# Two depthwise convolution layers: the exchange of partition halves moved from a copy of the inputs to the read of PSUM

## What was changed

The tiles HS0 and HS1, their semaphores and their copies are gone. Both pairs of a duo are read where they lie. The second pair's quarters still write to the other half, so its result stands in PSUM with the halves exchanged, and VectorE reads it with two instructions of 64 partitions each, upper to lower and lower to upper. The first pair keeps one instruction of 128 partitions. The band matrices of the second channel pair are loaded in the order of the unexchanged rows.

```diff
-            def swap0(u, group, qs):
-                sp.wait_ge(lo0_ready, u * NQ + qs.stop)
-                sp.dma_start(HS0[upper, qs, :, :], HL0[lower, qs, :, 1, :]).then_inc(swapped0[group], 16)
-                sp.dma_start(HS0[lower, qs, :, :], HL0[upper, qs, :, 1, :]).then_inc(swapped0[group], 16)
-
-            def swap1(u, group, qs):
-                b = u % 2
-                sp.wait_ge(lo1_ready, u * NQ + qs.stop)
-                sp.dma_start(HS1[upper, b, qs, :, :], HL1[lower, b, qs, :, 1, :]).then_inc(swapped1[b][group], 16)
-                sp.dma_start(HS1[lower, b, qs, :, :], HL1[upper, b, qs, :, 1, :]).then_inc(swapped1[b][group], 16)
...
-                for rows, first, step in ((lower, 0, 3), (upper, 1, 1)):
+                for rows, first in ((lower, 0), (upper, 1)):
                     sp.dma_start(HK[rows, n % 2, :, 0:ROW],
                                  bass.AP(tensor=hankel_d.tensor, offset=(n * CH + first) * ROWD,
-                                         ap=[[1, H], [step * ROWD, 2], [1, ROW]])).then_inc(hankel_loaded[n % 2], 16)
+                                         ap=[[1, H], [2 * ROWD, 2], [1, ROW]])).then_inc(hankel_loaded[n % 2], 16)
...
             def evacuate(d):
                 u, q = duo(d)
                 dve.wait_ge(l0_done, d + 1)
-                dve.scalar_tensor_tensor(xduo(u, q), ps_l0[:, :, :].rearrange("p s n -> p (s n)"),
-                                         1.0 / (ACT_SCALE * L0_SCALE), xduo(u, q), ALU.mult, ALU.add)\
-                    .then_inc(x1_ready, 1)
+                v = xduo(u, q)
+                for to, rows, s in ((slice(0, P), slice(0, P), 0), (lower, upper, 1), (upper, lower, 1)):
+                    cols = slice(s * PIX, (s + 1) * PIX)
+                    ins = dve.scalar_tensor_tensor(v[to, cols], ps_l0[rows, s, :], 1.0 / (ACT_SCALE * L0_SCALE),
+                                                   v[to, cols], ALU.mult, ALU.add)
+                ins.then_inc(x1_ready, 1)
...
                 dve.wait_ge(conv_done, d + 1)
-                for s in range(2):
-                    v = xduo(u, q)[:, s * PIX:(s + 1) * PIX]
+                for to, rows, s in ((slice(0, P), slice(0, P), 0), (lower, upper, 1), (upper, lower, 1)):
+                    v = xduo(u, q)[to, s * PIX:(s + 1) * PIX]
                     n = (u // NO) * NPAIR + 2 * q + s
-                    ins = dve.scalar_tensor_tensor(v, ps_l1[d % 2][:, s, :], SCALE[:, n:n + 1], v, ALU.mult, ALU.add)
+                    ins = dve.scalar_tensor_tensor(v, ps_l1[d % 2][rows, s, :], SCALE[to, n:n + 1], v,
+                                                   ALU.mult, ALU.add)
                 ins.then_inc(out_ready, 1)
...
-                pe.wait_ge(swapped0[q // 2], 32 * (u + 1))
...
-                h, l = ((HL0[:, q, n, 0, :], HS0[:, q, n, :]) for n in range(2))
+                h, l = ((HL0[:, q, n, 0, :], HL0[:, q, n, 1, :]) for n in range(2))
...
-                pe.wait_ge(swapped1[b][(q + 1) // 2], 32 * (u // 2 + 1))
...
-                h, l = ((HL1[:, b, q, n, 0, :], HS1[:, b, q, n, :]) for n in range(2))
+                h, l = ((HL1[:, b, q, n, 0, :], HL1[:, b, q, n, 1, :]) for n in range(2))
```

More of the change, by code:

```diff
@@ L76, in conv_block_kernel @@
         HL0 = sb("HL0", [P, NQ, 2, 2, PIX], f16)
-        HS0 = sb("HS0", [P, NQ, 2, PIX], f16)
         HL1 = sb("HL1", [P, 2, NQ, 2, 2, PIX], f16)
-        HS1 = sb("HS1", [P, 2, NQ, 2, PIX], f16)
         HK = sb("HK", [P, 2, 2, (TAPS + 1) * PITCH], f16)
@@ L142, in conv_block_kernel @@
         hankel_loaded = [sem(f"hankel_loaded{n}") for n in range(2)]
-        swapped0 = [sem(f"swapped0_{n}") for n in range(2)]
-        swapped1 = [[sem(f"swapped1_{n}{m}") for m in range(2)] for n in range(2)]
         index_ready = sem("index_ready")
@@ L275, in _ @@
                 s, a = t // NQ, t % NQ
-                if a == 2:
-                    if live(s + 1):
-                        swap0(s + 1, 0, slice(0, 2))
                 if there(t - FIN):
                     store(t - FIN)
-                if a == 0:
-                    if live(s - 2):
-                        swap1(s - 2, 0, slice(0, 1))
                 if there(t + LOAD):
                     load(t + LOAD)
[L286 to L291, removed]
                 if t == START + 2:
@@ L673, in conv @@
                 for t in range(len(passes) * taps):
-                    plain, crossed, weight = passes[t // taps]
+                    first, second, weight = passes[t // taps]
                     j = (reach, *(n for n in range(taps) if n != reach))[t % taps]
@@ L678, in conv @@
                         rows, cols = slice(r * H, (r + 1) * H), slice(to * H, (to + 1) * H)
-                        v = (plain, crossed)[s][rows, :].rearrange("p (i x) -> p i x", i=NI)
+                        v = (first, second)[s][rows, :].rearrange("p (i x) -> p i x", i=NI)
                         o = ps[cols, s, :].rearrange("p (i x) -> p i x", i=NI)
```

## What the kernel has to compute

```python
# x: (32, 384, 64, 64) float32
def _gn(v, G=32, eps=1e-5):          # 32 groups of 12 channels
    g = v.reshape(B_, G, C_ // G, H_, W_)
    m = jnp.mean(g, axis=(2, 3, 4), keepdims=True)
    s = jnp.var(g, axis=(2, 3, 4), keepdims=True)
    return ((g - m) / jnp.sqrt(s + eps)).reshape(v.shape)

# layer 0: shift each channel group by a rounded offset, then a depthwise 3x3
x = x + _L0_conv_ref(_gn(x), L0_conv_offset)
# layer 1: the sum of seven depthwise convolutions (7x7, 5x3, 3x5, 7x1 on 1x7, 5x1 on 1x5) and biases
x = x + _L1_conv_ref(_gn(x), L1_conv_w77, L1_conv_b77, L1_conv_w53, L1_conv_b53, L1_conv_w35,
                     L1_conv_b35, L1_conv_w7w, L1_conv_w7h, L1_conv_w5w, L1_conv_w5h)
```

## Baseline

| | |
|---|---|
| median of three runs | 3551.16 us |
| profiled execution, its own time | 3549.22 us |
| its span in the trace | 3547.4 us |
| granted TensorE clock, mean | 0.94 |
| TensorE busy | 2806.3 us (79%) |
| VectorE busy | 2334.2 us (66%) |
| ScalarE busy | 2048.2 us (58%) |
| GpSimd busy | 1628.2 us (46%) |
| DMA engines, share of the span | 86.9% |

### One profiled run, no edit

How to read it: one execution, slowest core, us unless ns; L and a number is a source line. 1 busy time by engine, 2 the same in 40 slices (tenths; PEclk the granted TensorE clock), 3 DMA queues, 4 the chain that set the end, 5 groups by cost and what they waited for, 6 DMA issues and landing times.

```text
span 3547.4 us, 111383 instructions
## 1 busy us (share of the span) xinstructions
PE 2806.3 (79%) x47878; PEld 1696.0 (48%) x47878; DVE 2334.2 (66%) x5012; ACT 2048.2 (58%) x2951; POOL 1628.2 (46%) x777
## 2 busy tenths in 40 slices
PE   1677887887887878787788877887877888778888
PEld 0344454444554445454445444454544444445555
DVE  5666676666676666766666666666666666666774
ACT  2555655665655556665566555656655665556563
POOL 2444544444544444454445444544444444445443
PEclk9899999999999999999999999999999999999999
DMA  6798898999998888998989888999899888899985
GB/s 125 150 201 187 184 202 196 194 200 197 195 205 186 193 185 195 207 197 189 200 196 195 184 190 191 195 199 202 194 194 195 192 191 187 183 197 195 203 193 130
DMA packets 1918908, 673.35 MB, mean 190 GB/s; under 512 B 1696626, under 2 KB 1893458, under 8 KB 1918418
## 3 DMA queue, kind: packets, MB, share of 16 engines
q1 hardware_dynamic: 1918418, 666.22, 86.9%
HBM read 262.39 MB, written 202.33 MB: 131 GB/s over the span
## 4 chain that ended last, share of the span: by engine, by line
PE 29%; SPq 22%; DVE 18%; DMA 15%; ACT 6%; POOL 6%; issue 4%; DVEq 0%; POOLq 0%; ACTq 0%
DMA HS<-HL 14%; PE ps_l_a L681 10%; PE ps_l_b L681 10%; DVE BN L539 9%; SPq L207 8%; PE ps_l L681 7%; ACT N L374 5%; SPq L216 4%; SPq L228 4%; POOL HL L341 4%; DVE X L621 3%; POOL HL L336 2%; SPq L222 2%; DVE X L609 2%; ACT HL L408 1%
## 5 line engine op out<-in xcount | busy, mean ns | idle before, releaser
L374 ACT ACTIVATE N<-X,COEF 128x384 f32<-128x384 f32 x2048 | 1253.2, 694 | 347.7 <-POOL HL L336 200.0
L341 POOL TENSOR_TENSOR HL<-N,HL 128x1024 f16<-128x1024 f32 x384 | 815.7, 2139 | 1362.7 <-ACT HL L408 1362.7
L681 PE MATMUL ps_l_a<-HL,WT 64*64 64x488 f16 (+3 forms) x8064 | 972.3, 397 | 250.0 <-DMA HS<-HL 249.2
L681 PE MATMUL ps_l_b<-HL,WT 64*64 64x488 f16 (+3 forms) x8064 | 964.2, 394 | 224.4 <-DMA HS<-HL 223.7
L336 POOL TENSOR_TENSOR HL<-N,HL 128x1024 f16<-128x1024 f16 x384 | 816.9, 2134 | 535.0 <-ACT HL L393 508.5
L681 PE MATMUL ps_l_a<-HS,WT 64*64 64x488 f16 (+3 forms) x8064 | 969.6, 397 | 0.0
L539 DVE BATCH_NORM_STATS2 BN<-X 128x6 f32<-128x384 f32 x2048 | 964.7, 544 | 0.1
L681 PE MATMUL ps_l_b<-HS,WT 64*64 64x488 f16 (+3 forms) x8064 | 962.0, 395 | 0.0
L681 PE MATMUL ps_l<-HL,MY 64*64 64x504 f16 (+1 forms) x6912 | 826.1, 380 | 40.2 <-DVE X L609 21.2
L681 PEld LDWEIGHTS ps_l_a<-HL,WT 64*64 64x64 f16 x8064 | 557.3, 113 | 620.6 <-issue 354.4
L681 PEld LDWEIGHTS ps_l_b<-HL,WT 64*64 64x64 f16 x8064 | 556.4, 113 | 592.9 <-issue 332.0
(11 more groups left out here) (84 smaller groups left out, 773.0 us busy)
## 6 DMA issues: line engine op xcount, KB each, us to landing
X<-in_x_dram SPq DMA_DIRECT2D x768, 256.0 KB, 4.8
out_dram<-X SPq DMA_DIRECT2D x768, 256.0 KB, 4.3
HS<-HL SPq DMA_DIRECT2D x512, 256.0 KB, 5.4
HS<-HL SPq DMA_DIRECT2D x512, 128.0 KB, 3.8
HK<-hankel_scratch SPq DMA_DIRECT2D x192, 261.0 KB, 5.4
HM<-shift_scratch SPq DMA_DIRECT2D x64, 144.0 KB, 4.3
hankel_scratch<-N SPq DMA_DIRECT2D x1, 830.2 KB, 4.2
shift_scratch<-MHL SPq DMA_DIRECT2D x1, 144.0 KB, 7.9
```

The lines of the kernel that those rows point to most:

```text
L341: pool.tensor_tensor(l, N1[:, q * DUO:(q + 1) * DUO], h, ALU.subtract).then_inc(lo1_ready, 1)
L374: ins = act.activation(dst[:, :, i, :], src[:, :, i, :], IDENT, scale=COEF[:, s % 2, 0, n:n + 1], bias=COEF[:, s % 2, 1, n:n + 1])
L681: ins = pe.matmul(o[:, :, x0:x1], weight(s, j)[rows, :], v[:, :, x0 + j - reach:x1 + j - reach], start=(t == 0), stop=(done is not None an ...
```

## Measured

The kernel now needs 0.71% more time.

The kernel after takes 3572.97 us (median of five runs, 3570.2 to 3574.57) against 3551.16 us (median of five in this comparison, 3530.98 to 3554.22): a ratio of 1.0071, with a 95% interval of 1.0043 to 1.0100. It is slower by 0.7%, although TensorE waits for no copy any more.

A forecast was written before the change was run, and what follows sets the result against it. The prediction took TensorE as busiest engine, 2806 of 3547 us, with VectorE rising above it to about 2915 but below the time. 3551 - 491 + 205 = 3265, plus about 55, gave 3320 us, range 3230 to 3450.

The forecast's parts named there:

- The copies' wait of 491.5 us goes: TensorE's waits for copies in layers 0 and 1: 491.5 us should go, GpSimd's low parts being ready earlier than the copies.
- VectorE grows by 580 us to 2915: VectorE's reads over 384 duos: residual +0.7 us, evacuation +0.6 to +1.0, some +580 us, to about 2915 us.
- The wait for the row sums grows by 205 us: TensorE's small sums matmul waits for VectorE's row sums: +1.4 us, or +1.8 at full clock, in each of 128 units.
- the overrun of the step before: VectorE's step before the row sums: 7.9 us against TensorE's 7.3 for a duo, another 0.6 us of wait.
- Some 55 us for a fuller VectorE at the tables and a lower clock: About 55 us added for table steps that find VectorE fuller and a clock granted less to a denser TensorE.
- The strongest way to the other side: VectorE's statistics, coefficients and normalisation loop with both layers, taking the whole delay; copies' wait only covered GpSimd: 3640 us; slower 0.08.
- VectorE, though busier than TensorE, stays below the time: VectorE's busy time, about 2915 us, goes above TensorE's but stays below the expected time of the kernel.

## Afterwards

### Why the prediction was wrong

I forecast 3320 us (3230 to 3450), faster by 6.5%. It measured 3573 us, slower by 0.7%. **The main cause: VectorE's reads in three instructions instead of one or two lie in a serial loop with TensorE and cost 612 us there, some 400 as a longer wait of TensorE and some 200 as a lower clock behind that wait; the removal of the copies gains 590 to 608 us, and the two cancel.** With the copies gone and VectorE's old reads the kernel took 2961 us (a single execution; this kernel leaves the second pairs' results in the wrong half); with the three crossed reads on top it is the kernel after, 3573 us. The third instruction is nearly all of the price: the crossing adds 0.09 us to each evacuation and residual, some 45 us in all if each of the four in a unit's loop counts in full (an estimate: 4 x 0.09 x 128).

The spans and TensorE's busy time (idle is the span less busy) show both halves:

| kernel | span | TensorE busy | idle | clock |
|---|---|---|---|---|
| before | 3547.4 | 2806.3 | 741.1 | 0.940 |
| copies removed alone | 2959.5 | 2672.0 | 287.5 | 0.978 |
| after (copies removed, three reads) | 3572.7 | 2878.0 | 694.7 | 0.889 |

1. *The copies' wait of 491.5 us goes, and GpSimd does not take its place: right, and too small.* Alone it was worth 588 us of span: 454 of idle time, and 134 of faster matmuls (clock 0.978 instead of 0.940), as TensorE ran on with fewer stops.

2. *VectorE grows by 580 us to 2915: too low, it grew by 721 to 3055.* That an instruction over 64 partitions costs what one over 128 does held (688 and 750 ns against 692 and 717). I had priced a residual's pieces at 0.69 us, which is busy time per instruction in the kernel before, where neighbours overlap (264.0 us / 384, while one lasts 729 ns), and an evacuation's at 0.61 to 0.73. The crossed pieces do not overlap: 528.6 us / 768 is their full 688 ns, and a residual's three take 2.22 us. The multiplications by the mask, which my sum left out, grew too, from 42.7 to 71.0 us. Read in place with the copies left in, the lower piece did overlap (1.28 us for two), and only the upper one stood apart. The Trainium skill, page "VectorE: DVE Perf Modes", section "Two Vector instructions with no wait between them", says that an instruction is held until all earlier ones have finished when one of its inputs or its output starts in another group of 32 partitions than the last ones in the same memory. By that rule both half pieces of the crossed read are held, and so is a whole piece right behind them; of the read in place only the upper piece and what follows it are. The traces agree, with 2.07 us for a crossed evacuation and 1.98 us (758.7 / 384) for one in place.

3. *The wait for the row sums grows by 205 us: the step that failed. It grew by 453, from 220.5 to 673.2 us, and these 248 us are nearly all of the 253 by which the forecast missed.* I had set one of VectorE's steps against TensorE's mean of 7.3 us for a duo, looked at one evacuation and the overrun of the step before, and treated the rest as slack. Both were wrong. The mean contains the stretches at the half clock; while VectorE works towards the row sums, TensorE runs at 6.62 us a duo. And the whole stretch from the end of layer 1 to the row sums has no slack: two residuals, two evacuations, two sets of statistics and the sums, 17.4 us in the trace (14.5 us, 1824.61 to 1839.11, with the copies gone and the old reads, 0.5 us of it a wait for TensorE's layer 0) against 13.2 us for TensorE's two duos. The difference is the wait of 4.2 us. VectorE's added work in the stretch is 3.4 us (0.85 for each evacuation, 0.84 for each residual), less what fills short waits that were there: the stretch is some 2.9 us longer. That is about 370 us in 128 units, and 402 us is what the wait grew by from the run with the copies gone and the old reads (271.3 us) to the kernel after.

4. *Some 55 us for a fuller VectorE at the tables and a lower clock: near in size, wrong in its reason.* Against the kernel before, TensorE's busy time grew by 72 us, but that is luck: it is the balance of 134 us won with the copies and 206 us lost to the longer wait. I feared less clock for a denser TensorE; at its densest, 90% busy with the copies gone and the old reads, it was granted 0.978, and what lowers the clock is the wait. In two units of the kernel after TensorE idled 4.2 us, the granted clock was 0.50 (1.2 of 2.4 GHz) for most or all of layer 0 behind it, and layer 0 took 3.3 and 4.0 us instead of 1.97. That layer 0 is in the loop. With filler matmuls in the wait the kernel took 3370 us and its clock was 0.980: 203 us less, close to the 206 us by which TensorE's busy time grew from the run with the copies gone and the old reads to the kernel after. The Trainium skill, page "TensorE: Matmul & The Clock Gate", section "Why this matters for your kernels", warns of idle gaps between bursts of matmuls; the trace agrees, with an idle wait of 4.2 us next to each of these two falls of the clock.

5. *The strongest way to the other side was a delay that goes whole into one loop while the copies' wait was only cover for GpSimd's lateness, at 3640 us: a loop was right, its path and the second half were not.* I gave slower 8 in 100 and the same 3; the 0.7% measured is nearest to the same. GpSimd's lateness is out by the 2961 us with the copies gone. The loop ran through statistics, coefficients and normalisation in my account. The chain of the kernel after has no share of ScalarE or GpSimd in it: the loop is closed by the order of TensorE's own queue, in which layer 0 and layer 1 stand behind the sums matmul. Moving that matmul behind layer 0, with no work changed, took the kernel after from 3573 to 3292 us.

6. *VectorE, though busier than TensorE, stays below the time: right.* It was 86% busy at 3573 us, and 94% at 3292 us with the sums matmul moved.

Three reads, each in its own half, cost only 115 us where the copies were left in (3684 against 3569 us), since the two waits then cover one another: the wait for the row sums grew by 361 us and those for the copies shrank by 375. I had used the copies' wait as a gain and VectorE's as a separate price; the runs add that neither can be read from the kernel before alone. How the 612 us divide between evacuation and residual was not tried; in the loop both come twice and their busy times grew alike (324 and 323 us).

### What to carry to other kernels

Before pricing work that moves to another engine, follow the chain once round a period and write down which instructions lie in it between the two points where the engines hand over to each other; added work in that stretch lengthens each period, less only the waits that it fills (here 2.9 us for 3.4 us of work), however idle the engine is on average. Compare the engines by their durations in that stretch at the clock granted there, not by busy time over count. And look at which small instruction stands ahead of large ones in an in-order queue: here a matmul of 0.4 us, placed behind the 36 matmuls of one layer 0, was worth 281 us.

### What the runs showed of the hardware

- A VectorE read across the halves lasts as long as one in place, 688 and 684 ns for 64 x 512 float32 out of PSUM, and 128 x 512 takes 692 ns. Only the overlap with the instruction ahead is lost, 0.09 us an evacuation. Half the partitions save no time.
- A wait of TensorE costs more than its length: 4.2 us of idle time in one unit were followed by a layer 0 of 3.3 us instead of 1.97. A shorter wait can do it too: with the copies gone and the old reads, one wait of 2.00 us was followed by a layer 0 of 3.7 us with the granted clock at 0.50 in most of it, while four waits of 1.37 and 1.38 us near it left layer 0 at 2.07 us and the clock at 1.00. With three reads and the copies left in, TensorE's idle time was what it had been, 741 us, and the 148 us of longer span in the profiles were all matmuls at a lower clock (0.884 against 0.940).
- Filler matmuls of 4.0 us in each wait made the whole kernel after 203 us faster (3370 against 3573 us, clock 0.980 against 0.889).
